# Projections of two attentions whose bf16 terms are read out of PSUM, with TensorE subtracting each term, and mask rows loaded from GpSimd's queue

## The chip, the core and the metric

The kernel runs on one core of a Trainium2 chip. A core has TensorE (matrix products into PSUM), VectorE, ScalarE, GpSimd, SyncE and DMA queues. In the profile these are PE (PEld for its weight loads), DVE, ACT, POOL and SP; a "q" behind a name is the engine's sequencer or its DMA queue. The metric is the device time of one execution in microseconds, lower is better; the time before is the median of three runs.

## The reference

A chain of four layers, each with an attention-like part and a second part, on one sequence of 2048 tokens with 128 features. The change touches the projections of the attentions of layers 0 and 3. Layer 0, in short:

```
h = layernorm(x) * (1 + scale) + shift
q = einsum('sd,hdk->hsk', h, W_query); k = ...W_key; v = ...W_val     # 16 heads of 8
p = softmax(q k^T / sqrt(8)); x = x + gate * (p v) W_out
```

Layer 3 projects in the same way and then runs two attentions on the result: a local one, each query over the 32 latest keys (that is what the mask rows are for), and a remote one over 64 pooled latent keys, with sigmoid gates computed from `q` that mix the two.

## The kernel before, in words

All of it is one program; stages follow each other, and each `Block` is a stage at whose end all engines meet. Tokens stand in 4 chunks of 512 (`NC4`, `c4`) or 16 tiles of 128 (`NT`, `c1`).

Scores need almost full fp32 precision, and fp32 matmuls are slow; so `q` and `k` are each written as a sum of three bf16 terms (`qp[0..2]`, `kp[0..2]`: high, middle, low), and the attention multiplies pairs of terms in bf16. `stage_project_parts` (used as `l0proj` and `l3proj`) makes these terms. TensorE multiplies `q`'s four chunks and `k`'s four into eight PSUM banks (L459), then the values tile by tile into banks that ScalarE has read (L464). ScalarE reads each chunk twice (L473): once as fp32 (`q` or `k`), once as bf16 (the high term). Then `rest_parts` (L419 to L421) works on whole operands in SBUF: rest = full - high, middle = bf16(rest), low = rest - middle. VectorE does `q` and the first 1280 columns of `k`, GpSimd the other 768. ScalarE copies the values into `V_aug` with 16 small activations (L479), and GpSimd has filled the rest of `V_aug` with two memsets (L494, L495).

In layer 0 the next stage gathers rows of the terms with DMAs from three queues (L585) ahead of its first scores. In layer 3 SyncE stores the six terms in DRAM (L452), three when `q` is through and three when `k` is; the latent stage's SyncE waits for all six (`stored`) and loads two groups of heads from there (L2166). Meanwhile the latent stage runs the remote attention on TensorE, VectorE, ScalarE and GpSimd: query projection (L2253), pooled keys and values (L2257), gates from `q` (L2261), then a loop over 16 tiles that starts with a reduction on VectorE (L2369). The local attention follows (L2489 on).

The local attention's operands `Q[b]` and `K[b]` hold 72 mask rows at the top, the same for every head of a group of four and for every group. Before, SyncE loads them for one head of buffer 0 ahead of layer 3's normalisation (L2176), VectorE copies them to the other heads of buffer 0 at the start of `l3proj` (`first_masks`), and to buffer 1 inside the latent stage (L2183); ScalarE copies them to buffer 2 at the start of the local stage (L2548). TensorE waits for the copies before a group's first scores.

## Time and profile before

| | us |
|---|---|
| median of 3 runs | 1798.97 |
| lowest and highest | 1798.73, 1800.34 |
| profiled execution, whole | 1805.37 |
| its span | 1803.6 |
| TensorE busy | 1262.4 (70%) |
| VectorE busy | 1327.3 (74%) |
| ScalarE busy | 880.1 (49%) |
| GpSimd busy | 247.4 (14%) |

All times in the rows are us from the start of the span, unless marked ns. A busy share is an average over stages with different limits, so the rows are read stage by stage: which engine ends last, and what the idle time ahead of an instruction waited for. [...] An fp32 matmul over 512 columns shows as two instructions. A DMA's row is the time of its issue, not of its data.

### The profile page before, as it was taken

Reading aid. Unit: us, or ns where it says so; the run is one execution under the profiler, and the core shown is the slowest. Engines: PE = TensorE matmul, PEld = TensorE weight load, DVE = VectorE, ACT = ScalarE, POOL = GpSimd, SP = SyncE. Lnnn points to the kernel's source line nnn. Section 1 sums busy time; section 2 is a strip of 40 time slices with the busy share of each in tenths; the row PEclk is TensorE's granted clock in tenths of the full one; section 3 lists DMA queues with packets and bytes.
Section 4 is the critical chain, followed back from the end, with each engine's and each line's share of the span. In section 5 each row is a group of like instructions: output and inputs, shape, how many; then the busy total and the mean of one; then the engine's idle time right before and its main releaser. Section 6 shows DMA issues by size and latency. Waiting matters only on the chain. (4 is left out here: it accounts for less than half of the span.)

```text
span 1803.6 us, 29594 instructions
## 1 busy us (share of the span) xinstructions
PE 1262.4 (70%) x10571; PEld 623.9 (35%) x10572; DVE 1327.3 (74%) x3499; ACT 880.1 (49%) x1680; POOL 247.4 (14%) x274
## 2 busy tenths in 40 slices
PE   5799999999999997557973633140316789823777
PEld 3122222222222224446962421120114346622445
DVE  5899999999999933375447236959697678577772
ACT  4079999999999995221210213040003355511543
POOL 4000000000000000013310332030003221000123
PEclk7589999999999998667995666575656798955677
DMA  1101000010000000000004431000001411021000
GB/s 55 49 3 29 27 20 20 23 28 26 20 20 25 15 2 15 1 28 1 1 1 180 117 71 31 0 1 1 0 0 38 140 30 48 4 99 51 21 19 28
DMA packets 43087, 58.05 MB, mean 32 GB/s; under 512 B 11978, under 2 KB 33549, under 8 KB 42542
## 3 DMA queue, kind: packets, MB, share of 16 engines
q1 hardware_dynamic: 37709, 49.43, 9.2%
q0 software_dynamic: 3968, 6.01, 1.3%
q8 instruction: 84, 1.38, 0.3%
q10 hardware_dynamic: 1264, 0.72, 0.2%
q14 instruction: 62, 0.51, 0.1%
HBM read 29.29 MB, written 13.63 MB: 24 GB/s over the span
## 5 line engine op out<-in xcount | busy, mean ns | idle before, releaser
L724 ACT ACTIVATE l0att_probs<-l0att_ps_sv 128x512 f32<-128x512 f32 x1024 | 555.7, 596 | 84.4 <-PE l0att_ps_sv L694 72.5
L761 DVE TENSOR_REDUCE l0att_half_negmax<-l0att_ps_m 128x1 f32<-128x1024 f32 x480 | 546.9, 1212 | 5.5 <-PE l0att_ps_m L633 5.5
L663 PE MATMUL l0att_ps_sv<-l0att_probs,l_V_aug 128*32 128x256 f32 x4096 | 330.8, 392 | 5.3 <-ACT l0att_pv_sb L715 5.3
L694 PE MATMUL l0att_ps_sv<-l_Q,l_K 51*128 51x512 bf16 x1024 | 200.6, 388 | 3.5 <-DMA l_Q<-l0att_nm_rows 1.1
L633 PE MATMUL l0att_ps_m<-l_K,l_Q 48*128 48x512 bf16 x960 | 185.8, 384 | 11.1 <-DVE l0att_half_negmax L761 7.1
L663 PEld LDWEIGHTS l0att_ps_sv<-l0att_probs,l_V_aug 128*32 128x32 f32 x4096 | 83.2, 108 | 198.8 <-issue 104.3
L694 PEld LDWEIGHTS l0att_ps_sv<-l_Q,l_K 51*128 51x128 bf16 x1024 | 49.5, 92 | 217.4 <-ACT l0att_probs L724 203.8
L350 PE MATMUL ada_ps<-ident_sb,xn 128*128 128x128 f32 x112 | 31.5, 449 | 87.2 <-DVE xn L338 86.7
L413 POOL CAST l0att_nm<-l0att_negmax 128x16 bf16<-128x16 f32 x16 | 3.1, 196 | 513.1 <-DVE l0att_negmax L737 513.1
L2554 ACT ACTIVATE l3loc_probs<-l3loc_ps_s 128x320 f32<-128x320 f32 x128 | 48.9, 435 | 36.0 <-PE l3loc_ps_s L2533 35.3
L2030 PE MATMUL l2spk_ps<-l_X,l_spikes_l_w2T 128*128 128x512 f32 x32 | 16.6, 683 | 68.2 <-DVE l_X L2054 68.2
L1833 DVE SCALAR_TENSOR_TENSOR l2spk_lif_v<-l2spk_U 128x64 f32<-128x64 f32 (+1 forms) x368 | 60.1, 204 | 0.0
L633 PEld LDWEIGHTS l0att_ps_m<-l_K,l_Q 48*128 48x128 bf16 x960 | 47.1, 95 | 28.3 <-DVE l0att_half_negmax L761 18.9
L2582 DVE TENSOR_REDUCE l3loc_negmax<-l3loc_ps_m 128x2 f32<-128x320 f32 x128 | 53.5, 481 | 4.0 <-PE l3loc_ps_m L2489 3.9
L350 PEld LDWEIGHTS ada_ps<-ident_sb,xn 128*128 128x128 f32 x112 | 20.6, 193 | 100.8 <-DVE xn L338 96.0
L1899 PE MATMUL l2mix_ps<-l_mix_l_wrkvo,l2mix_X 128*128 128x128 f32 x32 | 8.3, 441 | 62.7 <-DVE l2mix_X L1944 62.7
L2960 ACT ACTIVATE l3exp_passed<-l3f_experts_l_places,l3exp_neg_rank 128x257 bf16<-128x257 f32 x112 | 47.2, 499 | 0.0
L2044 ACT ACTIVATE l2spk_U<-l2spk_ps,l2spk_half_b 128x512 f32<-128x512 f32 x4 | 3.8, 1096 | 82.8 <-PE l2spk_ps L2030 82.8
L1731 DVE TENSOR_TENSOR l1exp_y<-l1exp_ps_y,mod_rows 64x512 f32<-64x512 f32 x24 | 16.4, 683 | 35.4 <-PE l1exp_ps_y L1700 35.4
L1325 POOL TENSOR_TENSOR l1chunk_C<-l1chunk_A,l_chunks_masks 128x2048 f32<-128x2048 f32 x7 | 31.6, 4527 | 69.4 <-DVE l1chunk_A L1347 40.6
L1362 DVE TENSOR_TENSOR l1chunk_T<-l1chunk_T,l1chunk_ps_t 128x512 f32<-128x512 f32 x20 | 13.8, 688 | 34.5 <-PE l1chunk_ps_x L1279 34.5
L1336 ACT ACTIVATE l1chunk_Y<-l1chunk_ps_y 128x512 f32<-128x512 f32 x24 | 14.3, 597 | 47.9 <-PE l1chunk_ps_y L1294 47.9
(591 smaller groups left out, 2361.9 us busy)
## 6 DMA issues: line engine op xcount, KB each, us to landing
l_Q<-l_qp SPq DMA_DIRECT2D x188, 32.0 KB
l_K<-l_kp SPq DMA_DIRECT2D x188, 32.0 KB
l1ffn_W<-in_l_expert_w_dram SPq DMA_DIRECT2D x1, 4096.0 KB
l3f_experts_l_w<-in_l_w_dram SPq DMA_DIRECT2D x2, 2048.0 KB
l_sorted_in<-l1ffn_zeros SPq DMA_DIRECT2D x1, 3072.0 KB
l1exp_rows<-l_sorted_in SPq DMA_DIRECT2D x6, 512.0 KB, 8.4
l_sorted_out<-l1exp_y SPq DMA_DIRECT2D x6, 512.0 KB, 4.7
l_Q<-l_q_parts SPq DMA_DIRECT2D x18, 128.0 KB
```

Of the source, the lines that this page charges most:

```text
L350: mm = pe.transpose(ps[:, t // 4, c1(t % 4)], normed[:, t, :], g.ident[:])
L633: mm = pe.matmul(dst[:, i * BANK:(i + 1) * BANK], Q[at, h % HEAD_BUFS, c1(t)], K[at, h % HEAD_BUFS, c4(2 * half + i)], start=True, stop=True)
L663: mm = pe.matmul(ps_v[32 * c:32 * c + 32, cols], V_aug[:, kt, h, :], probs[:, kt % 2, c, cols], start=(kt == 0 and part == 0), stop=(kt == ...
L694: pe.matmul(ps_s[:, (n + i) % 3, :], K[at, h % HEAD_BUFS, c1(kt)], Q[at, h % HEAD_BUFS, c4(2 * pair + i)], start=True, stop=True).then_inc ...
L724: act.activation(probs[:, kt % 2, c, :], ps_s[:, n % 3, :], ACT.Exp).then_inc(expd, 1)
L761: dve.tensor_reduce(half_negmax[:, h % 2, t, half:half + 1], src, AX_X, ALU.max, negate=True).then_inc(m_read, 1)
L1325: pool.tensor_tensor(C[:, l % 2, :, :], A[:], mask(l, NT), ALU.mult).then_inc(c_ready, 1)
L1833: link.mark(dve.scalar_tensor_tensor(v[:, half], U[:, t, half], 1.0, U[:, t, half], ALU.is_lt, ALU.mult))
L2030: mm = pe.matmul(ps[:, j, :], w2[:, f, :], X[:, f, c4(j)], start=(f == 0), stop=(f == 3))
L2554: act.activation(probs[:, n % 3, 2 * half:2 * half + 2, :].rearrange("p h c -> p (h c)"), ps_s[:, u % SCORE_BUFS, 0:2 * SPAN], ACT.Exp).th ...
L2582: dve.tensor_reduce(negmax[:, 2 * half:2 * half + 2, t], heads2(src[:, 0:2 * SPAN]), AX_X, ALU.max, negate=True).then_inc(m_read, 1)
L2960: ins = act.activation(passed[:, e % 2, t, :], place_row[:], ACT.Sign, bias=neg_rank[:, e, t:t + 1])
```

## The change

`stage_project_parts` is rewritten. A chunk stays in its PSUM bank: ScalarE reads it as bf16 (the high term), TensorE adds minus that term (`minus`, a bf16 identity times -1, as weights, `start=False`) to the bank, VectorE reads what is left as bf16 (middle), TensorE subtracts that too, and VectorE (even chunks) or ScalarE (odd chunks) reads the low term. The three steps of a chunk lie two chunks apart in the instruction order. `k` comes first, then `q`; the factor 8**-0.5 goes into the query weights (one ScalarE activation) and not into the reads. The fp32 `q` is written in layer 3 alone, the fp32 `k` nowhere. SyncE's stores wait for one term each. The values are read 512 columns at a time. GpSimd has no subtractions.

The mask rows of buffers 0 and 1 are each loaded whole, for four heads, by two DMAs from GpSimd's queue inside `l3proj` (`beside`, after the memsets). The two SyncE loads and VectorE's copies of both buffers go. ScalarE's copy to buffer 2 waits for buffer 0's DMAs.

```
-def stage_project_parts(nc, loads, w_name, g, name, V_aug, q, qp, kp, drams=(), stored=None, first=None):
-
-
-
-    POOL_COLS = slice(1280, S)
+def stage_project_parts(nc, loads, w_name, g, name, V_aug, qp, kp, q=None, drams=(), stored=None, beside=None):
+
+
+    CHUNKS = 2 * NC4
     with Stage(nc, name) as st:
         w = loads[w_name]
-        k = st.sb("k", [P, S])
-        rest = st.sb("rest", [P, S])
-        pool_rest = st.sb("pool_rest", [P, POOL_COLS.stop - POOL_COLS.start])
-        ps = st.ps("ps", [P, 8, BANK])
-        chunk_done = st.sem("chunk_done")
-        chunk_read = st.sem("chunk_read")
+        minus = loads["minus16"]
+        ps = st.ps("ps", [P, CHUNKS, BANK])
+        scaled = st.sem("scaled")
+        full_done = st.sem("full_done")
+        high_read = st.sem("high_read")
+        rest_done = st.sem("rest_done")
+        middle_read = st.sem("middle_read")
+        last_done = st.sem("last_done")
+        low_read = [st.sem("even_low_read"), st.sem("odd_low_read")]
         v_done = st.sem("v_done")
         v_filled = st.sem("v_filled")
-        pool_parts_done = st.sem("pool_parts_done")
-        pool_chain = st.sem("pool_chain")
-        parts_done = st.sem("parts_done")
-        chain = st.sem("chain")
+
+        def term(n, i):
+            return (kp, qp)[n // NC4][i][:, c4(n % NC4)]
+
         with st.block() as block:
 
             @block.sync
             def _(sp):
-                for n, (parts, dram) in enumerate(zip((qp, kp), drams)):
-                    sp.wait_ge(parts_done, n + 1)
-                    if n == 1:
-                        sp.wait_ge(pool_parts_done, 1)
-                    for i in range(3):
-                        sp.dma_start(dram[i], parts[i][:]).then_inc(stored, 16)
+                for m, (parts, dram) in enumerate(zip((kp, qp), drams)):
+                    read = NC4 * (m + 1)
+                    sp.wait_ge(high_read, read)
+                    sp.dma_start(dram[0], parts[0][:]).then_inc(stored, 16)
+                    sp.wait_ge(middle_read, read)
+                    sp.dma_start(dram[1], parts[1][:]).then_inc(stored, 16)
+                    for done in low_read:
+                        sp.wait_ge(done, read // 2)
+                    sp.dma_start(dram[2], parts[2][:]).then_inc(stored, 16)
 
             @block.tensor
             def _(pe):
                 pe.wait_ge(loads.done, loads.all)
-                for m in range(2):
-                    for j in range(NC4):
-                        pe.matmul(ps[:, 4 * m + j, :], w[:, m, :], g.hT[:, c4(j)], start=True,
-                                  stop=True).then_inc(chunk_done, 1)
-                for t in range(NT):
-                    if t % 4 == 0:
-                        pe.wait_ge(chunk_read, t // 4 + 1)
-                    mm = pe.matmul(ps[:, t // 4, c1(t % 4)], g.hT[:, c1(t)], w[:, 2, :], start=True, stop=True)
-                    if t % 4 == 3:
+                for s in range(CHUNKS + 4):
+                    if s < CHUNKS:
+                        if s == NC4:
+                            pe.wait_ge(scaled, 1)
+                        pe.matmul(ps[:, s, :], w[:, 1 - s // NC4, :], g.hT[:, c4(s % NC4)], start=True, stop=True,
+                                  skip_group_check=True).then_inc(full_done, 1)
+                    if 2 <= s < CHUNKS + 2:
+                        n = s - 2
+                        pe.wait_ge(high_read, n + 1)
+                        pe.matmul(ps[:, n, :], minus[:], term(n, 0), start=False, stop=True,
+                                  skip_group_check=True).then_inc(rest_done, 1)
+                    if s >= 4:
+                        n = s - 4
+                        pe.wait_ge(middle_read, n + 1)
+                        pe.matmul(ps[:, n, :], minus[:], term(n, 1), start=False, stop=True,
+                                  skip_group_check=True).then_inc(last_done, 1)
+                    if s >= CHUNKS:
+                        j = s - CHUNKS
+                        pe.wait_ge(low_read[j % 2], j // 2 + 1)
+                        for t in range(4 * j, 4 * j + 4):
+                            mm = pe.matmul(ps[:, j, c1(t % 4)], g.hT[:, c1(t)], w[:, 2, :], start=True, stop=True)
                         mm.then_inc(v_done, 1)
 
             @block.scalar
             def _(act):
-                for n in range(2 * NC4):
-                    act.wait_ge(chunk_done, n + 1)
-                    for dst in (q, qp[0]) if n < NC4 else (k, kp[0]):
-                        ins = act.activation(dst[:, c4(n % NC4)], ps[:, n, :], ACT.Identity,
-                                             scale=L0_K ** -0.5 if n < NC4 else 1.0)
-                    ins.then_inc(chunk_read, 1)
-                for j in range(NC4):
-                    act.wait_ge(v_done, j + 1)
-                    for t in range(4):
-                        act.activation(V_aug[:, 4 * j + t, :, 0:L0_K],
-                                       ps[:, j, c1(t)].rearrange("p (h k) -> p h k", h=L0_H), ACT.Identity)
+                act.wait_ge(loads.done, loads.all)
+                act.activation(w[:, 0, :], w[:, 0, :], ACT.Identity, scale=L0_K ** -0.5).then_inc(scaled, 1)
+                for s in range(CHUNKS + 4):
+                    if s < CHUNKS:
+                        act.wait_ge(full_done, s + 1)
+                        if q is not None and s >= NC4:
+                            act.activation(q[:, c4(s - NC4)], ps[:, s, :], ACT.Identity)
+                        act.activation(term(s, 0), ps[:, s, :], ACT.Identity).then_inc(high_read, 1)
+                    n = s - 4
+                    if n >= 0 and n % 2 == 1:
+                        act.wait_ge(last_done, n + 1)
+                        act.activation(term(n, 2), ps[:, n, :], ACT.Identity).then_inc(low_read[1], 1)
+                    j = s - CHUNKS
+                    if j >= 0:
+                        act.wait_ge(v_done, j + 1)
+                        act.activation(V_aug[:, 4 * j:4 * j + 4, :, 0:L0_K],
+                                       ps[:, j, :].rearrange("p (t h k) -> p t h k", t=4, h=L0_H), ACT.Identity)
 
             @block.vector
             def _(dve):
-                link = Chain(dve, chain)
-                if first is not None:
-                    first(dve)
-                for n, (parts, full, cols) in enumerate(((qp, q, slice(0, S)), (kp, k, slice(0, POOL_COLS.start)))):
-                    dve.wait_ge(chunk_read, NC4 * (n + 1))
-                    rest_parts(link, dve, [p[:, cols] for p in parts], rest[:, cols], full[:, cols], parts_done)
-                    dve.wait_ge(parts_done, n + 1)
+                for s in range(CHUNKS + 2):
+                    if s < CHUNKS:
+                        dve.wait_ge(rest_done, s + 1)
+                        dve.tensor_copy(term(s, 1), ps[:, s, :]).then_inc(middle_read, 1)
+                    n = s - 2
+                    if n >= 0 and n % 2 == 0:
+                        dve.wait_ge(last_done, n + 1)
+                        dve.tensor_copy(term(n, 2), ps[:, n, :]).then_inc(low_read[0], 1)
 
             @block.gpsimd
             def _(pool):
                 pool.memset(V_aug[:, :, :, L0_K + 1:], 0.0).then_inc(v_filled, 1)
                 pool.memset(V_aug[:, :, :, L0_K:L0_K + 1], 1.0).then_inc(v_filled, 1)
-                pool.wait_ge(chunk_read, 2 * NC4)
-                rest_parts(Chain(pool, pool_chain), pool, [p[:, POOL_COLS] for p in kp], pool_rest[:], k[:, POOL_COLS],
-                           pool_parts_done)
-                pool.wait_ge(pool_parts_done, 1)
+                if beside is not None:
+                    beside(pool)
                 pool.wait_ge(v_filled, 2)
...
-def load_mask_rows(sp, d, Q, K, placed):
+def load_mask_rows(eng, d, Q, K, buf, placed):
     for operand, name in ((Q, "local_mask_q"), (K, "local_mask_k")):
-        sp.dma_start(operand[0][0:MASK_ROWS, 0, :], d[name]).then_inc(placed, 16)
+        eng.dma_start(operand[buf][0:MASK_ROWS],
+                      bcast(d[name].unsqueeze(1), MASK_ROWS, GROUP, S + WINDOW)).then_inc(placed, 16)
...
-                for operand in (Q, K):
-                    copy_mask_rows(dve.tensor_copy, operand, 1, mask_copied)
...
-                            pe.wait_ge(mask_copied[grp % GROUP_BUFS], 2)
+                            if grp % GROUP_BUFS < 2:
+                                pe.wait_ge(mask_placed[grp % GROUP_BUFS], 16 * 2)
+                            else:
+                                pe.wait_ge(mask_copied, 2)
...
+                act.wait_ge(mask_placed[0], 16 * 2)
                 for operand in (Q, K):
-                    copy_mask_rows(lambda out, in_: act.activation(out, in_, ACT.Identity), operand, 2, mask_copied[2])
+                    act.activation(operand[2][0:MASK_ROWS], operand[0][0:MASK_ROWS], ACT.Identity)\
+                       .then_inc(mask_copied, 1)
...
-        load_mask_rows(nc.sync, d, Q, K, mask_placed)
...
+            def load_masks(pool):
+                for b in range(2):
+                    load_mask_rows(pool, d, Q, K, b, mask_placed[b])
```

## Rows read from the trace of the kernel before

**Rows 1.** Timeline, layer-0 projection: start us, length us, engine, line, operation, [idle before <-releaser].
```profile
20.64 10.16 PE L459 MATMUL l0proj_ps<-hT,l_parts_l_wqkv 128*128 128x512 f32 x16 [1.18 <-PEq L326]
...
28.52 2.29 DVE L419 TENSOR_TENSOR l0proj_rest<-l0q_q,l_qp 128x2048 f32<-128x2048 f32 x1 [9.59 <-ACT l_qp L473]
...
30.64 3.73 PE L464 MATMUL l0proj_ps<-l_parts_l_wqkv,hT 128*128 128x128 f32 x32
...
31.71 0.70 ACT L473 ACTIVATE l_kp<-l0proj_ps 128x512 bf16<-128x512 f32 x1
...
32.19 3.01 ACT L479 ACTIVATE l_V_aug<-l0proj_ps 128x128 f32<-128x128 f32 x16
...
38.65 2.81 DVE L421 TENSOR_TENSOR l_kp<-l0proj_rest,l_kp 128x1280 bf16<-128x1280 f32 x1
...
42.02 0.73 SPq L585 DMA_DIRECT2D l_Q<-l_qp  x1
```

**Rows 2.** Windows, layer-0 projection: length, engines' busy us, PEclk, DMA share, GB/s.
```profile
26.00:27.50 1.50, 1.50 (x4) 0.64 (x3) 0.00 (x0) 1.18 (x3) 0.09 (x1) 0.74 0.00 0
```

**Rows 3.** Timeline of TensorE: fp32 weight loads, then a bf16 matmul and its follower.
```profile
28.07 0.19 PEld L459 LDWEIGHTS l0proj_ps<-hT,l_parts_l_wqkv 128*128 128x128 f32 x1 [0.24 <-issue]
...
28.50 0.19 PEld L459 LDWEIGHTS l0proj_ps<-hT,l_parts_l_wqkv 128*128 128x128 f32 x1 [0.24 <-issue]
...
1445.15 0.38 PE L2275 MATMUL l3lat_ps_a<-l_latent_lat_causal,l_latent_ident 128*128 128x512 bf16 x1
...
1445.46 1.12 PE L2277 MATMUL l3lat_ps_a<-l3lat_gk,l3lat_gqT 64*128 64x512 f32 x2
```

**Rows 4.** Timeline, layer-3 projection and start of the latent stage.
```profile
1385.19 5.01 POOL L494 MEMSET l_V_aug<- 128x5888 f32 x1 [4.58 <-POOLq L326]
...
1390.14 0.56 POOL L495 MEMSET l_V_aug<- 128x256 f32 x1
...
1402.15 2.81 DVE L421 TENSOR_TENSOR l3q_kp<-l3proj_rest,l3q_kp 128x1280 bf16<-128x1280 f32 x1
...
1405.82 0.78 SPq L452 DMA_DIRECT2D l_k_parts<-l3q_kp  x1
...
1407.12 6.34 PE L2253 MATMUL l3lat_ps_a<-hT,l_latent_l_wg 128*64 128x512 f32 x8 [9.49 <-PEq L443]
...
1407.41 2.28 DVE L2354 TENSOR_REDUCE l3lat_pooled<-hT 128x64 f32<-128x2048 f32 x1
...
1413.62 3.76 PE L2261 MATMUL l3lat_ps_r<-l3lat_gate_m,l3q_q 128*128 128x32 f32 x32
...
1417.17 2.31 DVE L2183 COPY l_K<-l_K 72x8320 bf16<-72x8320 bf16 x1
...
1420.16 0.69 DVE L2369 TENSOR_REDUCE l3lat_top<-l3lat_ps_a 128x8 f32<-128x512 f32 x1 [0.68 <-PE l3lat_ps_a L2277]
```

**Rows 5.** Windows, layer-3 projection and start of the latent stage.
```profile
1388.50:1390.00 1.50, 1.50 (x4) 0.57 (x3) 1.50 (x2) 1.05 (x3) 1.50 (x1) 0.93 0.00 0
...
1402.00:1403.50 1.50, 0.00 (x0) 0.00 (x0) 1.47 (x2) 0.00 (x0) 1.50 (x1) 0.62 0.46 178
...
1412.50:1414.00 1.50, 1.50 (x10) 0.77 (x9) 0.27 (x1) 1.09 (x2) 0.00 (x0) 0.96 0.47 145
```

**Rows 6.** Groups by line: busy us, mean ns of one | idle before, releaser.
```profile
L2798 POOL DMA_INDIRECT out_dram<-l3exp_rows,l3exp_ids x16 | 17.8, 1110 | 31.1 <-DVE l3exp_rows L3026 28.7 <-issue 2.4
...
L2571 DVE COPY l3loc_pv_sb<-l3loc_ps_v 128x512 f32<-128x512 f32 x16 | 11.0, 685 | 11.8 <-PE l3loc_ps_v L2516 11.8
...
L2469 POOL DMA_DIRECT2D l_Q<-l3loc_nm_rows x12 | 7.3, 613 | 57.6 <-DVE l3loc_nm_rows L2588 57.4 <-issue 0.2
```

**Rows 7.** Windows, ahead of the layer-3 projection and inside the latent stage.
```profile
1382.50:1384.00 1.50, 1.50 (x7) 0.91 (x5) 1.01 (x4) 1.09 (x2) 0.00 (x0) 0.50 0.68 163
...
1440.00:1450.00 10.00, 8.62 (x46) 5.02 (x45) 7.76 (x16) 3.57 (x6) 3.31 (x4) 1.00 0.01 2
```

**Rows 8.** Timeline, first matmul of the local attention.
```profile
1476.43 0.57 PE L2489 MATMUL l3loc_ps_m<-l_K,l_Q 120*128 120x160 bf16 x6 [0.98 <-PEq L2241]
```

37 lines of the change are left out of this document (13 added, 24 removed).

## The prediction

> **What bounds the kernel now.** On one core the question is which engine ends each stretch last. I read the timeline of the two projection stages, then the granted clock over the same stretches, then the start of the stage behind each.
>
> Layer 0: TensorE runs from 20.64 us to 34.37 us, ScalarE copies the values until 35.20, and VectorE, which has waited 9.59 us for the fourth `qp` chunk, then subtracts and casts alone until 41.46; the next stage's first DMA starts 0.56 us later, at 42.02 [rows 1]. So for seven microseconds VectorE alone sets the end.
>
> Layer 3 has the same shape: VectorE ends at 1404.96, SyncE then issues the last stores until 1406.60, and the latent stage begins at 1407.12 [rows 4]. [...] In the latent stage TensorE is the path: VectorE's first reduction waits 0.68 us for it [rows 4].
>
> **The change, part by part.** *VectorE's and GpSimd's subtractions go.* TensorE adds minus one times each bf16 term to the chunk still in PSUM, so a chunk passes matmul, ScalarE copy, matmul, VectorE copy, matmul, last copy, with a lead of two chunks between steps. TensorE becomes the engine that ends last. [...]
> - eight fp32 chunks of two instructions each, 0.43 us apart at the high clock [rows 3]: 16 x 0.43 = 6.88 us;
> - sixteen bf16 subtractions. A bf16 matmul of this shape, followed by an fp32 one, holds TensorE 0.31 us [rows 3]. No row shows two in a row; I bound one by half an fp32 instruction, 0.21 us (an estimate), below, and by 0.31 above. Ten of the sixteen are followed by an fp32 matmul: I take 10 x 0.31 + 6 x 0.21 = 4.36 us; bounds 3.36 and 4.96;
> - the values, as before: 3.73 us [rows 1].
>
> Sum 14.97 us, bounds 13.97 and 15.57. The stage starts at the low clock, and each microsecond there does half the work. In layer 0 the clock rose at 26.78 (in the window 26.0 to 27.5 its mean is 0.74 [rows 2]), 6.14 us after the start, which adds 3.07; in layer 3 it rose at about 1388.6 [rows 5], 3.4 us after the start, which adds 1.7. I keep both times, since TensorE is as busy from the start as before. The old chain also pays half of any such delay (its `qp` chunks come from the same matmuls), so another moment of the rise moves both kernels alike.
>
> *Layer 0:* 20.64 + 14.97 + 3.07 = 38.68 for TensorE. Behind its last matmul come handoff and last copy: 34.37 to 35.20 before, 0.83 us [rows 1]. End 39.51 against 41.46: **1.95 us won**, bounds 1.35 and 2.95. The loads behind it, up to the first score matmul, are unchanged.
>
> *The covers:* ScalarE has at most 20 copies (scaling the weights, 8 high terms, 4 times `q` in layer 3, 4 low terms, 4 value copies), at the longest 0.70 us [rows 1] 14 us, within TensorE's 16.7 to 18. VectorE has 12 copies out of PSUM at 0.685 us [rows 6], 8.2 us. Both cost nothing while they keep within the lead; uncovered, ScalarE is the first to count (rival C). The scaling of the query weights is awaited at the fifth chunk, long after it. `minus16` is one more load of 32 KB on SyncE's queue, behind the weights and ahead of the whole normalisation: nothing.
>
> *Layer 3:* 1385.2 + 14.97 + 1.7 = 1401.87 for TensorE, 1402.7 with the last value copy. On SyncE the six stores now go out one by one as terms complete; only that of the last low term is left at the end. That term is read before the last values, about 1402.0, and an issue takes up to 0.78 us [rows 4]: 1402.8. Before: 1406.60. **3.8 us won**, bounds 3.2 and 4.8.
>
> *The mask rows.* Two SyncE DMAs ahead of the stage, two copies on VectorE ahead of its subtractions and two inside the latent stage go. The latter end at 1419.48, before VectorE waits for TensorE [rows 4]: removed alone they are worth nothing. If the earlier TensorE of the next paragraph met them, they would cost most of their 4.6 us; the change takes them away. In their place GpSimd issues four DMAs behind its two memsets, from 1390.70 on [rows 4]. The trace has no issue of this size. The nearest rows: 0.61 us for a direct DMA of three rows, 1.11 us for an indirect one of 128 [rows 6]. One of the new DMAs has 72 x 4 = 288 rows: by the step between these rows 0.61 + 285 x 0.004 = 1.75 us, by proportion 288/128 x 1.11 = 2.5 us. I take 1.75, since part of an indirect issue does not grow with rows: four end at 1397.7, by the other at 1400.7, both before 1402.8, so nothing on the path; above 3.0 us each they would be (rival D). Queued behind them on GpSimd is nothing until the latent stage's first scaling.
>
> Their data, four times 72 x 4 x 4160 B, is 4.79 MB and shares the DMA engines with the stores and group loads. At 163 GB/s, the rate just ahead of the stage [rows 7], 29 us. The DMA engines are quiet from 1440 on (share 0.01 [rows 7]) and the local attention asks at 1476.43 [rows 8]: 36 us apart, and still some 28 when that stage starts earlier. I count nothing.
>
> *The latent stage.* It now starts 1.4 us after TensorE's last matmul, not 9.49. I expect the clock to stay high. Then its eight first instructions take 8 x 0.43 = 3.44 us and the second group 0.3: 3.74 us to L2261 instead of 6.50 (1407.12 to 1413.62 [rows 4]). The pooling on VectorE, done 2.8 us after the start [rows 4], is still ahead. **2.75 us won**; bounds 0 (clock low) and 2.75.
>
> Total 1.95 + 3.8 + 2.75 = **8.5 us**. The profiled execution takes 1805.37 us (span 1803.6 and 1.77 around it), 0.36% above the median of 1798.97: it becomes 1796.9, and the median 1790.5.
>
> **The rivals.** *B: the clock falls between the stages.* For it: the gap of 9.49 us did bring it down [rows 4, 5]. Against it: in the projection it stayed high for some 4.7 us after the last matmul, at 1397.63 (1407.12 less 9.49), more than the new gap. The 2.75 us are lost: 1793.2. If it is low in L2261 too (3.76 us before), up to that much more: 1797. [...]
>
> *C: handoffs set the pace.* If each subtraction holds TensorE for a handoff of 0.2 us (0.83 less a copy of about 0.6 [rows 1]), that is 16 x 0.2 = 3.2 us a stage and 6.4 in both: 1796.9. Against it: the lead of two chunks is about 2.7 us, and a handoff with two copies needs 1.5.
>
> *D, the other side: GpSimd's issues hold the stage.* The stage ends only when GpSimd is through. If an issue has to wait for room until data has moved, four last as long as their data: at 163 GB/s until 1420.1 instead of 1406.6, 13.5 us lost, and the latent stage starts cold as before; less layer 0's 1.95 that is 1810.5. It shows from 3.0 us an issue and is slower than before from 4.45 (1390.70 + 4 x 4.45 = 1408.5, 1.95 past 1406.6). Against it: the GpSimd issues that the trace has take 0.61 and 1.11 us on average [rows 6]. [...]
>
> **How the numbers follow.** Forecast 0.52; B 0.20; C 0.12; D 0.08; something that I don't see (rounding that differs and moves the repeats of the layer-2 loop, an added DMA delay) 0.08. About 0.2%, 3.6 us, is what a measurement of this kernel can tell from no change. Forecast, B and a quarter of C are faster by more: 0.75. The rest of C, a quarter of D and half of the unseen are within: 0.15. The rest is slower: 0.10. The range: below, the low bounds of both stages, 2.0 us more won, and 1.5 for what the clock does elsewhere, 1787; above, the colder B and C, 1798.
>
> **What would show it.** Right: no VectorE tensor_tensor in either projection, TensorE without waits there and ending near 38.7; the latent stage's first matmul near 1401.4 on the new time axis, its pitch 0.43 us; four GpSimd issues under 2 us each. Wrong: TensorE waiting on ScalarE or VectorE at the subtractions (C); a pitch of 0.86 us in L2253's place (B); GpSimd last at the stage's end (D); a clock that rises much later in either projection, at half a microsecond for each; the local attention waiting for mask rows.

## The result and the profile after

The changed kernel takes 1790.23 us (median of 9 runs, 1786.16 to 1794.85) against 1798.79 us (9 runs of before, 1797.22 to 1800.34): 8.56 us less, a ratio of 0.9949, 95% interval [0.9939, 0.9959]. Run again beside two groups of experiments it gave 0.9960 [0.9947, 0.9974] and 0.9963 [0.9951, 0.9975], 6.7 to 8.2 us by the medians. The forecast was 8.5 us. Its parts fared less well: both projections gave more than was forecast, and the latent stage gave much less.

The profiled execution takes 1793.06 us (span 1791.1), 12.3 us less than that of before. Stages that the change does not touch differ between the two as well. From the first routing matmul of layer 0's feed-forward to layer 1's first projection matmul it is 4.7 us shorter (69.43 instead of 74.14); the run of the mask rows alone, below, has the same 69.43 there with both projections old. From the local attention's first matmul to the end it is 3.1 us longer (330.24 instead of 327.17); the kernel with layer 0 alone changed has 330.95 there, that with the mask rows alone 327.05. Both differences belong to the executions that were profiled, not to the change. So I read the change from its own stages.

**Layer 0's projection.** TensorE's timeline (start, length, engine, line, operation, count, [idle before <- releaser]), then the end of the stage on ScalarE and SyncE:

```profile
20.85 4.42 PE L466 MATMUL l0proj_ps<-hT,l_parts_l_wqkv 128*128 128x512 f32 x6 [1.18 <-PEq L326]
25.11 0.38 PE L471 MATMUL l0proj_ps<-l_kp,l_parts_minus 128*128 128x512 bf16 x1
25.32 1.02 PE L466 MATMUL l0proj_ps<-hT,l_parts_l_wqkv 128*128 128x512 f32 x2
...
27.25 0.38 PE L471 MATMUL l0proj_ps<-l_kp,l_parts_minus 128*128 128x512 bf16 x1
27.47 0.38 PE L476 MATMUL l0proj_ps<-l_kp,l_parts_minus 128*128 128x512 bf16 x1
27.69 1.02 PE L466 MATMUL l0proj_ps<-hT,l_parts_l_wqkv 128*128 128x512 f32 x2
...
35.52 1.05 PE L482 MATMUL l0proj_ps<-l_parts_l_wqkv,hT 128*128 128x128 f32 x8
```

```profile
36.62 0.60 ACT L502 ACTIVATE l_V_aug<-l0proj_ps 128x512 f32<-128x512 f32 x1
```

```profile
37.52 0.74 SPq L607 DMA_DIRECT2D l_Q<-l_qp  x1
```

A line's length is not what TensorE pays: the subtraction at 27.25 is 0.38 us long, and the next one starts 0.22 behind it. So I count from one start to the next. A subtraction costs 0.21 or 0.22 us, whether the next matmul is bf16 (27.25 to 27.47) or fp32 (25.11 to 25.32, 27.47 to 27.69). No line of the stage behind the first carries idle time. The stage, from its first matmul to the next stage's first DMA, takes 16.67 us instead of 21.38 [rows 1]. The granted clock reads 0.50 or 1.00 in every window without a change of it, in the profiles of all fourteen runs; these are the low and the high clock here and in the prediction, and a value between them says how the window is shared out. In the kernel before, two weight loads of layer 0's fp32 instructions and windows around them (length, busy us of PE, PEld, DVE, ACT, POOL, granted clock, DMA share, GB/s) show what each is worth:

```profile
22.48 0.34 PEld L459 LDWEIGHTS l0proj_ps<-hT,l_parts_l_wqkv 128*128 128x128 f32 x1 [0.52 <-issue]
23.34 0.34 PEld L459 LDWEIGHTS l0proj_ps<-hT,l_parts_l_wqkv 128*128 128x128 f32 x1 [0.52 <-issue]
```

```profile
22.49:26.59 4.10, 4.10 (x6) 1.68 (x5) 0.00 (x0) 2.62 (x5) 3.60 (x2) 0.50 0.00 0
27.21:30.64 3.43, 3.43 (x9) 1.52 (x8) 2.12 (x1) 3.25 (x8) 0.00 (x0) 1.00 0.00 0
```

From one fp32 instruction of 512 columns to the next it is 0.86 us at 0.50 and 0.43 at 1.00 (28.07 to 28.50 [rows 3]): a microsecond at the low clock does half the work. An fp32 chunk is two such instructions (eight chunks stand as x16 [rows 1]), 0.86 us at the high clock where a bf16 matmul of the same width takes 0.21 to 0.22. The windows of the changed kernel put the clock's rise close to 24:

```profile
20.00:24.00 4.00, 3.15 (x4) 1.51 (x5) 0.00 (x0) 1.40 (x3) 3.19 (x1) 0.50 0.00 0
24.00:26.00 2.00, 2.00 (x6) 0.77 (x5) 0.48 (x1) 1.20 (x2) 2.00 (x2) 0.98 0.00 0
```

The mean of 0.98 from 24 to 26 means 0.08 us at the low clock: the rise comes at about 24.1, 3.25 us after the start, where it came 6.14 us after the start before [rows 2]. That earlier rise alone is worth (6.14 - 3.25) / 2 = 1.45 us. At an equal rise the stage is 4.71 - 1.45 = 3.3 us shorter. The runs below bear this out. In ten profiles with the new projection and no zero matmuls, this stage takes 15.06 us plus half of its time at the low clock (0 to 4.9 us), to within 0.03 us. With the old one it takes 20.75 and 21.28 us where the clock rises 4.65 and 5.95 us after the start (layer 3 alone, mask rows alone). By the same reckoning the new one is 3.2 to 3.4 us shorter each time.

**Layer 3's projection and the latent stage.** TensorE, then VectorE's wait for its first scores, GpSimd's four issues, ScalarE's last value copy, and SyncE's last store and first group load:

```profile
1390.64 1.05 PE L482 MATMUL l3proj_ps<-l_parts_l_wqkv,hT 128*128 128x128 f32 x8
1392.68 3.62 PE L2266 MATMUL l3lat_ps_a<-hT,l_latent_l_wg 128*64 128x512 f32 x8 [0.98 <-PEq L445]
1396.13 0.39 PE L2270 MATMUL l3lat_ps_t<-l3lat_pooled,l_latent_l_wg 128*64 128x64 f32 x4
1396.46 4.15 PE L2274 MATMUL l3lat_ps_r<-l3lat_gate_m,l3q_q 128*128 128x32 f32 x32
1400.54 2.07 PE L2279 MATMUL l3lat_ps_r<-l_latent_l_r_out,l3lat_gv 64*128 64x128 f32 x8
1402.54 0.61 PE L2288 MATMUL l3lat_ps_a<-l_latent_lat_causal,l_latent_ident 128*128 128x512 bf16 x1
1403.08 2.07 PE L2290 MATMUL l3lat_ps_a<-l3lat_gk,l3lat_gqT 64*128 64x512 f32 x2
```

```profile
1405.19 0.69 DVE L2380 TENSOR_REDUCE l3lat_top<-l3lat_ps_a 128x8 f32<-128x512 f32 x1 [7.34 <-PE l3lat_ps_a L2290]
```

```profile
1381.30 0.90 POOL L2196 DMA_DIRECT2D l_Q<-in_local_mask_q_dram  x1
1382.20 0.76 POOL L2196 DMA_DIRECT2D l_K<-in_local_mask_k_dram  x1
1382.93 0.72 POOL L2196 DMA_DIRECT2D l_Q<-in_local_mask_q_dram  x1
1383.64 0.71 POOL L2196 DMA_DIRECT2D l_K<-in_local_mask_k_dram  x1
```

```profile
1391.73 0.60 ACT L502 ACTIVATE l_V_aug<-l3proj_ps 128x512 f32<-128x512 f32 x1
```

```profile
1391.79 0.32 SPq L457 DMA_DIRECT2D l_q_parts<-l3q_qp  x1
...
1408.48 0.74 SPq L2186 DMA_DIRECT2D l_Q<-l_q_parts  x1
```

The projection starts at 1375.99 on this axis, so it takes 16.69 us to the latent stage's first matmul, 5.2 less than the 21.89 of before (1385.23 to 1407.12 [rows 4]); some 0.15 of this is a clock that rose 3.2 us after the start instead of 3.5. The latent stage starts warm, as forecast: 3.78 us to the gate products (1392.68 to 1396.46) instead of 6.50. But those products then take 4.08 us, the four products for R behind them 2.00 us, and VectorE gets its first scores 12.51 us after the stage's start; before, it was 13.04 (1407.12 to 1420.16 [rows 4]). Of 2.72 us won at the gate products, 0.53 are left at the first reduction. The windows show why, here and in a second profile of the same program:

```profile
1396.40:1400.00 3.60, 3.60 (x34) 3.54 (x31) 1.28 (x2) 1.81 (x2) 0.00 (x0) 0.95 1.04 305
1400.00:1417.00 17.00, 16.08 (x39) 7.77 (x40) 7.92 (x14) 5.97 (x9) 2.08 (x2) 0.51 0.82 222
```

```profile
1393.20:1396.00 2.80, 2.80 (x27) 2.79 (x26) 1.28 (x2) 1.76 (x2) 0.00 (x0) 1.00 1.02 385
1396.00:1420.00 24.00, 23.08 (x62) 12.03 (x62) 10.68 (x20) 7.09 (x11) 4.05 (x4) 0.51 0.72 197
```

The clock falls from 1.00 to 0.50 while TensorE is busy with the gate products, 3.2 us after their start in the first profile and 3.1 in the second, and stays there for 17 us in the first and 24 in the second. In the kernel before, whose gate products began at 1413.62 [rows 4], it held through them and was then low for 14 us:

```profile
1413.60:1419.00 5.40, 5.40 (x44) 4.99 (x43) 5.27 (x4) 2.87 (x4) 0.00 (x0) 1.00 0.48 132
1419.00:1433.00 14.00, 13.09 (x29) 5.36 (x29) 8.69 (x16) 4.87 (x8) 3.06 (x3) 0.52 0.51 137
```

In all, the latent stage of before spends some 19 us at the low clock, 5.5 ahead of the gate products (from 1407.12 to the rise at 1412.6 [rows 4, 5]) and 14 behind them; that of after spends 17 or 24, all of it behind their start. Half of the difference is about what the stage as a whole wins or loses.

The mask data take the DMA engines (a share of 1.04 in the first window of after above): the group loads start 16.4 us after the last store's issue ends, where it was 4.1 before. SyncE's wait ahead of them, 15.9 us and 3.6 before, ends with the landing of a store. The row of a DMA is its issue: those of the four mask loads last 0.71 to 0.90 us, and their data landed 18.9 us (`l_Q`) and 24.6 us (`l_K`) after the issue, by the medians. Nobody waits for the group loads; the local attention's first matmul waits 0.98 us, as before [rows 8]:

```profile
1460.86 0.57 PE L2504 MATMUL l3loc_ps_m<-l_K,l_Q 120*128 120x160 bf16 x6 [0.98 <-PEq L2254]
```

The stages by layer 3's profiles, all from TensorE's starts (projection: its first matmul to the latent stage's; to gates: from there to the first gate product; gates: from there to the first product for R; first reduction and whole stage: from the latent stage's first matmul to VectorE's first reduction and to the local attention's first matmul):

| kernel | projection | to gates | gates | first reduction | latent stage |
|---|---|---|---|---|---|
| before | 21.89 | 6.50 | 3.69 | 13.04 | 69.31 |
| layer 0 alone | 21.73 | 6.41 | 3.69 | 13.03 | 69.22 |
| mask rows alone | 21.53 | 6.67 | 3.68 | 13.03 | 69.64 |
| after, first | 16.69 | 3.78 | 4.08 | 12.51 | 68.18 |
| after, second | 16.60 | 3.78 | 4.16 | 12.59 | 71.36 |
| after, third | 16.68 | 3.78 | 4.08 | 12.51 | 68.16 |
| layer 3 alone | 16.83 | 3.78 | 3.95 | 12.38 | 68.24 |

The latent stage with a warm start takes either 68.2 us, 1.1 less than before, or 71.4, 2.05 more. That may account for part of the 8.7 us over which the changed kernel's runs spread; only profiled executions show the form, so this is not shown. Two expectations below speak of 67.2 and 70.4 us: that is the same stage without the 0.98 us of waiting at its end.

### The profile page after: what moved, and what is told of

It reads as the page before. It is cut to its first block and busy times, and to the rows that moved or that the text cites. A ratio compares the mean times of both kernels' runs of the same rounds, so it can differ in the third digit from the quotient of the medians.

```text
span 1791.1 us, 29631 instructions
## 1 busy us (share of the span) xinstructions
PE 1263.3 (71%) x10601; PEld 624.3 (35%) x10604; DVE 1307.2 (73%) x3507; ACT 878.9 (49%) x1654; POOL 235.7 (13%) x272
## 5 line engine op out<-in xcount | busy, mean ns | idle before, releaser
L1751 DVE TENSOR_TENSOR l1exp_y<-l1exp_ps_y,mod_rows 64x512 f32<-64x512 f32 x24 | 16.4, 683 | 35.4 <-PE l1exp_ps_y L1720 35.4
## 6 DMA issues: line engine op xcount, KB each, us to landing
l_Q<-in_local_mask_q_dram POOLq DMA_DIRECT2D x2, 1170.0 KB, 18.9
```

## The experiments

**One layer at a time.** The first kernel takes the new projection in layer 0 only and keeps the old function and the old mask rows in layer 3; the second does the reverse.

```diff
# layer 0 alone
-            stage_project_parts(nc, for_parts, "l0_wqkv", g, "l0proj", V_aug, q, qp, kp)
+        stage_project_parts_new(nc, for_parts, "l0_wqkv", g, "l0proj", V_aug, qp, kp)
# layer 3 alone
-            stage_project_parts(nc, for_parts, "l3_wqkv", g, "l3proj", V_aug, q, qp, kp,
-                                (q_parts, k_parts), stored, first_masks)
+            stage_project_parts(nc, for_parts, "l3_wqkv", g, "l3proj", V_aug, qp, kp, q, (k_parts, q_parts), stored,
+                                load_masks)
```

> The new projection in layer 0 alone; layer 3 and its mask rows as before. My theory now: TensorE's matmul after a bf16 subtraction starts 0.21 us later whatever comes next, so the stage's TensorE work is 14.0 us and not 14.97; with the clock rising as early in both kernels, the stage shortens by about 3.3 us, VectorE subtracts nothing in it, and nothing downstream gives it back: 3.3 us faster than before (2.0 to 4.5), a ratio near 0.9982. By the sum of the prediction: 1.95 us faster (1.35 to 2.95). Rival, the handoffs pace TensorE (C): TensorE waits at its subtractions and the stage ends as late as before: 0, within 1 us.

Measured: ratio 0.9971 [0.9959, 0.9984], that is 5.2 us less (2.9 to 7.4); by the medians 1796.35 against 1799.78, 3.4 us. The 3.3 us lie inside; the prediction's 1.95 lie outside, and its upper bound of 2.95 just inside. Layer 3's rows are those of before (table).

> The new projection and the new mask rows in layer 3 alone; layer 0 as before. My theory now: the stage shortens by about 4.8 us and the latent stage starts warm, which wins 2.7 us up to its second group of matmuls, but the clock then falls in the 32-column gate matmuls and gives some 2 us of that back: 5 to 6 us faster than before, a ratio of 0.9967 to 0.9972. By the prediction's sum: 3.8 + 2.75 = 6.55 us. Rival B, the clock is low from the latent stage's first matmul: 3.8 to 4.8. Rival D, GpSimd's issues hold the stage: slower than before. The saved times of the first two runs should add up to that of the whole change, 8.56 us, if the two stages don't act on each other.

Measured: 0.9981 [0.9967, 0.9995], 3.4 us less (0.9 to 5.9); by the medians 1796.69, 3.1 us. That is below the 5 to 6 expected, though the interval reaches them. The latent stage starts warm here too (3.78 us to the gate products), so rival B does not hold. The profile has 5.1 us from the projection and 1.1 from the latent stage; in its longer form, which this profile did not meet, the sum would be 5.1 - 2.05 = 3.0. Both halves together, 5.2 + 3.4 = 8.6 us by the ratios and 6.5 by the medians, make up the whole.

**The mask rows.** The third kernel keeps both old projections and only moves the mask rows (VectorE's four copies go); the fourth is the changed kernel with buffer 1's rows copied by VectorE in the latent stage again, while GpSimd loads buffer 0 alone.

```diff
# mask rows alone (GpSimd, in the old projection)
                 pool.memset(V_aug[:, :, :, L0_K:L0_K + 1], 1.0).then_inc(v_filled, 1)
+                if beside is not None:
+                    beside(pool)
                 pool.wait_ge(chunk_read, 2 * NC4)
...
# copies again (VectorE, latent stage of the changed kernel)
+                dve.wait_ge(mask_placed[0], 16 * 2)
+                for operand in (Q, K):
+                    dve.tensor_copy(operand[1][0:MASK_ROWS], operand[0][0:MASK_ROWS]).then_inc(mask_placed[1], 16)
```

> Both projections as before, only the mask rows moved: four loads from GpSimd's queue behind its two memsets, no copies on VectorE. My theory: no difference (within 1 us). VectorE's two copies ahead of its subtractions end at 1391.94 in the trace of before, where the fourth chunk that it needs is read at 1392.0; the two in the latent stage end before it waits for TensorE; GpSimd's four issues (0.7 to 0.9 us each in the trace of after) fit into the 5.3 us in which it waits for the last chunk. The data crowd the stores, so the group loads start later (some 20 us behind the last store instead of 4), which nobody waits for. Rival: the four issues push GpSimd's own subtractions or the stores' crowding reaches the local attention: slower by 1 to 5 us. Rival: the removal of VectorE's copies was worth part of the change: faster by up to 4.6 us.

Measured: 0.9997 [0.9984, 1.0011]: no difference. In its latent stage the two copies are gone, and VectorE waits longer for the same moment, 13.03 us after the stage's start as before:

```profile
1410.69 0.67 DVE L2354 TENSOR_TENSOR l3lat_gv<-l3lat_ps_t,l_latent_head_rows 64x512 f32<-64x512 f32 x1
1416.34 0.69 DVE L2362 TENSOR_REDUCE l3lat_top<-l3lat_ps_a 128x8 f32<-128x512 f32 x1 [4.97 <-PE l3lat_ps_a L2272]
```

Its group loads start at 1419.67, 16.9 us behind the last store's issue, which ends at 1402.79, so it is the mask data that delay them, and again nothing waits. The mask part of the change is worth nothing by itself.

> The changed kernel, but the mask rows of buffer 1 are copied by VectorE in the latent stage from buffer 0 (two copies of 2.3 us, behind the two products L2372), and GpSimd issues two loads instead of four. By the prediction's sentence, the copies meet the earlier TensorE and cost most of 4.6 us: 2.5 to 4.6 us slower than the changed kernel, 4 to 6 us faster than before. By what the trace of after shows (VectorE waits 7.34 us for its first scores behind those products): the copies are still hidden, no difference from the changed kernel, within 1 us, some 8.5 us faster than before. The group loads should start several microseconds sooner behind the last store, since half of the mask data is gone.

Measured: 0.9940 [0.9923, 0.9958], median 1789.07: not slower than the changed kernel. Its VectorE timeline:

```profile
1392.42 0.67 DVE L2372 TENSOR_TENSOR l3lat_gv<-l3lat_ps_t,l_latent_head_rows 64x512 f32<-64x512 f32 x1
1395.93 2.32 DVE L2377 COPY l_Q<-l_Q 72x8320 bf16<-72x8320 bf16 x1 [2.84 <-DMA l_K<-in_local_mask_k_dram]
1398.18 2.32 DVE L2377 COPY l_K<-l_K 72x8320 bf16<-72x8320 bf16 x1
1400.41 0.68 DVE L2383 TENSOR_REDUCE l3lat_top<-l3lat_ps_a 128x8 f32<-128x512 f32 x1
```

The copies wait 2.84 us for the mask rows, and the first reduction still comes 12.48 us after the stage's start (1387.93), as in the changed kernel; there is no idle time left ahead of it, so the cover is just used up. TensorE's low clock (0.50 from 7.0 us after the stage's start) provides it: where the clock held (the seven wide matmuls, below), the first scores came 11.03 us after the start, and these copies end at 12.57. With half the mask data, the group loads start 10.5 us after the last store's issue (1387.36 to 1397.84). The prediction had the copies cost most of 4.6 us if the earlier TensorE met them; its first scores came only 0.5 us earlier, and the copies cost nothing.

This run also had layer 0's projection at the high clock throughout (1.00 from 19.4 us on), and so prices it without the rise:

```profile
20.65 2.81 PE L466 MATMUL l0proj_ps<-hT,l_parts_l_wqkv 128*128 128x512 f32 x6 [1.18 <-PEq L326]
23.30 0.38 PE L471 MATMUL l0proj_ps<-l_kp,l_parts_minus 128*128 128x512 bf16 x1
...
33.71 1.05 PE L482 MATMUL l0proj_ps<-l_parts_l_wqkv,hT 128*128 128x128 f32 x8
```

Six fp32 instructions take 2.65 us here, 4.26 in the first profile. The last eight values take 0.89 us more (an earlier eight, in the first profile, start at 34.42 and their follower at 35.31), so TensorE ends at 34.60: 13.95 us of work.

**The subtraction's price, and whether TensorE has slack.** Each subtraction is followed by a matmul of the same shape whose weights are zeros; the second subtraction of a chunk has the same edit.

```diff
                         pe.matmul(ps[:, n, :], minus[:], term(n, 0), start=False, stop=True,
+                                  skip_group_check=True)
+                        pe.matmul(ps[:, n, :], zero[:], term(n, 0), start=False, stop=True,
                                   skip_group_check=True).then_inc(rest_done, 1)
...
```

> The changed kernel with one more bf16 matmul of the same shape behind each of the 16 subtractions of a stage, whose weights are zeros (it adds nothing to the sum). It prices the subtraction by itself and asks whether TensorE sets the end of both stages. Theory: each costs the 0.215 us that the traces show between a bf16 matmul and the next, TensorE has no slack, so 16 x 0.215 = 3.4 us a stage and 6.9 us in all slower than the changed kernel (6.4 to 8 with those that fall at the low clock), 1 to 2 us faster than before. Rival C, handoffs pace the stage and TensorE has slack at them: under 3 us slower than the changed kernel. Price of a switch between bf16 and fp32 (0.1 us each, as the prediction took): no more switches than before, so the same 3.4 us a stage; only a cost above it would speak for it.

Measured: median 1799.38 against 1792.48 for the changed kernel beside it, 6.9 us, and 0.9994 [0.9985, 1.0004] against before. Layer 0 ran at the high clock here too (1.00 from 19.2 us on):

```profile
20.92 2.81 PE L469 MATMUL l0proj_ps<-hT,l_parts_l_wqkv 128*128 128x512 f32 x6 [1.49 <-POOL l0proj_zero L525]
...
37.44 1.05 PE L489 MATMUL l0proj_ps<-l_parts_l_wqkv,hT 128*128 128x128 f32 x8
```

From first matmul to the last line's start it takes 16.52 us instead of 13.06: 3.46 for sixteen matmuls, 0.216 each. All of it reaches the end, since the stage up to the next stage's first DMA takes 18.52 us instead of 15.06: TensorE has no slack, and handoffs do not pace the stage (rival C). In layer 3 the projection takes 19.98 us instead of 16.6 to 16.7.

**The gap ahead of the latent stage.** GpSimd clears a scratch tile twice behind TensorE's last matmul of layer 3's projection, which holds the stage.

```diff
                 pool.wait_ge(v_filled, 2)
+                if scratch is not None:
+                    pool.wait_ge(v_done, NC4)
+                    for i in range(2):
+                        pool.memset(scratch[:], 0.0).then_inc(held, 1)
+                        pool.wait_ge(held, i + 1)
```

> The changed kernel, with the end of layer 3's projection held back: behind TensorE's last matmul GpSimd clears a scratch tile twice (some 4 us each by the 5.01 us for 5888 columns in the trace), so that TensorE idles some 8 to 9 us ahead of the latent stage, as it did in the kernel before. It asks what the gap alone does to the clock. Theory: the clock falls in the gap, the latent stage's first group of matmuls takes 6.5 us again up to the gate matmuls instead of 3.8, and the gate matmuls then run at the high clock (3.7 instead of 4.1 us): the whole is 8 to 9 us slower than the changed kernel, near the time of before. Rival, the warm start has another cause than the short gap (the layer's busier TensorE ahead of it): the first group still takes 3.8 us.

Measured: median 1802.56, 10.1 us above the changed kernel beside it; 1.0011 [1.0000, 1.0021] against before. TensorE, and the windows of the gap and behind it:

```profile
1398.35 5.03 PE L2273 MATMUL l3lat_ps_a<-hT,l_latent_l_wg 128*64 128x512 f32 x8 [8.51 <-PEq L447]
...
1403.54 3.76 PE L2281 MATMUL l3lat_ps_r<-l3lat_gate_m,l3q_q 128*128 128x32 f32 x32
```

```profile
1394.00:1398.00 4.00, 0.00 (x0) 0.00 (x0) 0.00 (x0) 0.00 (x0) 3.90 (x1) 0.55 1.04 314
1398.00:1401.00 3.00, 2.65 (x4) 0.82 (x5) 2.62 (x4) 0.59 (x1) 0.00 (x0) 0.50 1.04 364
1401.00:1403.50 2.50, 2.50 (x10) 0.96 (x8) 0.14 (x1) 1.26 (x3) 0.00 (x0) 0.96 1.06 293
```

The gap alone brings the clock down, at 1394.4, 4.5 us into it, and the gate products then run at the high clock (3.69 us), as expected. The cold start costs less here than expected, 5.19 us to the gate products instead of 6.5, since the clock rises 2.8 us after the stage's start and not 5.5. By the rows this kernel loses 7.5 us in the projection and has a latent stage of 69.68 us; the measured 10.1 us are 1 to 2 more than the 8 to 9 expected, which I leave open.

**The order of the latent stage.** The first two scores go ahead of the products for R.

```diff
                 pe.wait_ge(gkv_ready, 2)
-                for c in range(4):
-                    mm = pe.matmul(ps_r[:, 1, c1(c)], gv[:, 2 * c:2 * c + 2, :].rearrange("p h n -> p (h n)"),
-                                   r_out[:], start=True, stop=True)
-                mm.then_inc(r_done, 1)
...
                 score(0)
                 score(1)
+                for c in range(4):
+                    mm = pe.matmul(ps_r[:, 1, c1(c)], gv[:, 2 * c:2 * c + 2, :].rearrange("p h n -> p (h n)"),
+                                   r_out[:], start=True, stop=True)
+                mm.then_inc(r_done, 1)
...
                         act.activation(probs[:, t % PROBS], sc[:, t % 2], ACT.Exp).then_inc(expd, 1)
+                    if t == 0:
+                        act.wait_ge(r_done, 1)
+                        act.activation(R[:].rearrange("p c f -> p (c f)"), ps_r[:, 1, :], ACT.Identity).then_inc(r_copied, 1)
```

> The changed kernel, with the latent stage's matmuls reordered: the first two tiles' scores are issued ahead of the four products for R (L2279), and ScalarE copies R behind its first exponential. It follows the 7.34 us for which VectorE waits for its first scores. Theory: the first reduction comes 1.1 to 2.1 us earlier (the time of L2279 at the high or the low clock) and the stage ends that much earlier: 1 to 2 us faster than the changed kernel. Rival, the tiles behind it are paced by TensorE at the low clock, so the head start is used up before the clock rises: 0, within 0.5 us.

Measured: 0.9949 [0.9936, 0.9963], median 1790.47 against 1792.48 beside it. The first reduction comes 10.45 us after the stage's start, 2.1 us sooner, and the stage takes 67.52 us. The clock falls all the same, 3.1 us after the start of the gate products (1393.12):

```profile
1396.00:1402.10 6.10, 6.10 (x15) 2.66 (x15) 1.38 (x2) 2.51 (x3) 0.00 (x0) 0.52 1.05 321
```

The earlier reduction is there; two microseconds between the medians, with runs that overlap (1784.74 to 1791.02 against 1790.28 to 1794.11), are not told from none.

> The changed kernel once more, for a second profile of the same program. Theory: its stages with the same instructions take times that differ between executions by where the clock rises and falls, and by nothing else. Layer 0's projection should take TensorE 13.95 us plus half of what it spends at the low clock; the feed-forward of layer 0 and the local attention may move by 2 to 3 us each against the first profile. Median about 8.5 us faster than before, executions spread over some 9 us. Rival, the spread comes from the transfers (mask rows, stores): then stages differ at equal clock.

Measured: median 1792.48, 0.9960 [0.9947, 0.9974]. Its latent stage has the longer form (71.36), its layer 0 takes 16.81 us, the first profile's 16.67 and half of the 0.28 us by which the clock rises later. So the two differ by the clock, as expected, in the stages read here.

**What brings the clock down.** Seven, and fourteen, matmuls of 512 columns among the gate products; they add nothing to the result. The edit shown is that with seven; the other kernel has such a matmul at every `t` from 2 on.

```diff
                 for t in range(NT):
+                    if t >= 2 and t % 2 == 0:
+                        if t == 2:
+                            pe.wait_ge(gq_copied, NC4)
+                        pe.matmul(ps_a[:, 3, :], ident16[:], bcast(causal[:, t:t + 1, :], P, LAT_H, LATENTS),
+                                  start=True, stop=True)
                     mm = pe.matmul(ps_r[:, 0, 2 * L3_H * t:2 * L3_H * (t + 1)], q[:, c1(t)],
```

> The changed kernel with seven extra bf16 matmuls of 512 columns among the sixteen gate products (32 columns each) of the latent stage; they write a PSUM bank that a score overwrites later and add nothing to the result. It asks whether the fall of the clock comes from what TensorE does in the gate products: in the three profiles of the stage that starts warm (the changed kernel twice, layer 3 alone) the clock falls 3.0 to 3.5 us after their start, and stays low for 17 or 24 us. Theory: with the wide matmuls between them the clock stays high; the gate products then take 3.7 + 7 x 0.215 = 5.2 us instead of 4.1, L2279 1.1 instead of 2.1, the first scores 1.76 instead of 2.65, and the slow stretch is gone: the stage takes 2 to 4 us less than the 67.2 us of its shorter form, so 2 to 4 us faster than the changed kernel, a ratio of 0.992 to 0.994 to before. Rival, the clock falls at a time that these products don't set (the gap ahead of the stage): it falls as before, 3.0 to 3.5 us after the start, and the kernel is 0 to 2.5 us slower than the changed kernel.

Measured: median 1785.82, 0.9913 [0.9894, 0.9933] against before, a little better than expected, though the interval takes in 0.992 to 0.993. The windows of the latent stage and VectorE's first reduction:

```profile
1393.80:1398.50 4.70, 4.70 (x41) 4.46 (x39) 1.28 (x2) 1.79 (x2) 0.00 (x0) 1.00 1.02 387
1398.50:1407.00 8.50, 6.41 (x24) 2.91 (x24) 5.56 (x10) 4.16 (x6) 1.13 (x2) 1.00 1.02 221
1407.00:1411.00 4.00, 4.00 (x15) 2.56 (x13) 2.24 (x5) 1.81 (x4) 1.35 (x2) 0.57 0.52 156
1411.00:1424.00 13.00, 11.58 (x62) 6.99 (x62) 9.84 (x21) 4.69 (x8) 4.20 (x5) 1.00 0.52 137
```

```profile
1401.09 0.69 DVE L2385 TENSOR_REDUCE l3lat_top<-l3lat_ps_a 128x8 f32<-128x512 f32 x1 [5.87 <-PE l3lat_ps_a L2295]
```

The clock stays high through the gate products and the first scores; the low stretch of 17 or 24 us has shrunk to about 3.4. The DMA share is the same 1.02 as in the second profile above, so the mask data do not bring the clock down by themselves. The seven extra matmuls cost 1 us on the gate products (4.68 instead of 3.69), the first reduction comes at 11.03, and the stage takes 64.59 us instead of 68.2 or 71.4.

> The same with fourteen extra matmuls, one ahead of each gate product from the third on: twice the dose. Theory: the clock stays high; the gate products take 3.7 + 14 x 0.215 = 6.7 us, 1.5 us more than with seven; 0.5 to 2.5 us faster than the changed kernel. If seven do not keep the clock and fourteen do, the share of wide matmuls decides; if neither does, the rival holds: 1 to 4 us slower than the changed kernel.

Measured: median 1787.57, 0.9931 [0.9915, 0.9948]. The gate products take 5.62 us, not the 6.7 expected, and the stage 67.14: the clock holds there too. By the profile the second seven cost 2.5 us of the stage: 0.9 in the gate products, and the later low stretch lasts some 6.9 us instead of 3.4:

```profile
1406.00:1414.00 8.00, 7.76 (x22) 4.04 (x22) 3.60 (x8) 2.23 (x4) 2.27 (x3) 0.57 0.55 145
```

The runs do not tell seven from fourteen.

> The last two edits to the latent stage together: the first two tiles' scores ahead of the products for R, and seven wide matmuls among the gate products. Theory: the clock stays high in the gate products and the first scores come 1.1 us earlier still (the time of L2279 at the high clock): the latent stage takes 62 to 64 us, the kernel is 4 to 6 us faster than the changed kernel beside it and 12 to 15 us faster than before. Rival, with the products for R moved between scores and the first turn the clock falls there instead: 1 to 3 us faster than the changed kernel only.

Measured: median 1785.77, 0.9922 [0.9909, 0.9935], against 1793.26 for the changed kernel beside it: 7.5 us faster than that, more than the 4 to 6 expected, and 14.2 faster than before. The gate products with both scores take 7.24 us at the high clock, the first reduction comes at 9.84 and the stage takes 63.84 us, 0.75 less than with the seven matmuls alone. Of these kernels, the one with the seven matmuls and this one are the fastest; no run tells them apart.

> The changed kernel a third time, on the same chip as the run before, to compare with it directly, and for a third profile. Theory: the latent stage has its clock fall 3.0 to 3.5 us after the start of the gate products again and takes 67.2 or 70.4 us; the median lies 7 to 9 us below before.

Measured: median 1793.26 (1787.01 to 1797.88, 12 runs), 0.9963 [0.9951, 0.9975]; gates 4.08, latent stage 68.16, layer 0 at the high clock from the start (1.00 from 18.9 us on; 15.06 us to the next stage's first DMA).

## Why the prediction came out, step by step

*What bounds the kernel.* Right: with VectorE's subtractions gone, TensorE and ScalarE's copy of its last values end both stages, with no slack (the zero matmuls: 6.9 us for 32 of them).

*TensorE's work, 14.97 us.* Mis-sized: 13.95 at the high clock, the low bound. The step that failed is "10 x 0.31": I read 0.31 us from a bf16 matmul with an fp32 one behind it [rows 3] as the price of that succession. Here the same succession takes 0.21, so those 0.31 us belong to that place in the latent stage; what makes them is not shown. The count was off too: nine of the sixteen are followed by an fp32 matmul, not ten (0.1 us). The half instruction of 0.21, my estimate for two bf16 matmuls in a row, holds for all sixteen: at the high clock the next start comes 0.2158 us behind a subtraction, in the mean over the profiles with the new projection. Sixteen are 3.45 us instead of 4.36, and the sum would have been 14.06, near the 13.95 measured.

*The clock's rise.* I kept 6.14 us for layer 0. It differs from execution to execution of the same program: 3.25 in the first profile of after, ahead of the start in the third. As I said, it moves both kernels alike (the old projection's 20.75 to 21.38 us above); it is why one pair of profiles overstates or understates the change.

*Layer 0, 1.95 us.* 3.3 at an equal rise: 1.0 in TensorE's work, 0.9 of it the subtractions, and 0.26 in the handoff (0.30 us from the last copy to the next DMA, 0.56 before). A miss that I had put at nothing: the loads behind it take 6.1 to 6.3 us to the first score in eleven profiles with the new projection, and 6.8 in three with the old. What shortens them was not tried.

*Layer 3, 3.8 us.* 5.2: TensorE ends 1.1 us earlier than I had it, again 1.0 of it in its work. The other 0.3 lie behind it. The last store's issue takes 0.32 us, not the 0.78 that I took from a queue with three in a row [rows 4], and ends at 1392.11; ScalarE's last value copy ends the stage, at 1392.33, and the next one begins 0.35 us behind it, where before it began 0.52 behind the store (1406.60 to 1407.12 [rows 4]). (ScalarE has 21 copies, not 20; with the cover that it has, this changes nothing.)

*The mask rows, nothing.* Right in the sum, wrong in two prices: GpSimd's issues take 0.71 to 0.90 us, not 1.75, so the step of 0.004 us a row between a direct and an indirect issue was not a price of rows (288 rows cost 0.1 to 0.3 us more than three; that a part of an indirect issue does not grow with its rows was my estimate, and no run shows it); and the copies in the latent stage would have cost nothing. The data delay the group loads by 12.3 us, inside the slack that I had counted.

*The latent stage, 2.75 us.* Here the step failed that mattered most. The warm start came, to the hundredth (2.72). I carried it through to the end of the stage as if what comes behind kept its price. But the clock fell within the gate products, where it had held through them before, and the stage takes 1.1 us less or 2.05 more than before. The gain was given back in a longer low stretch behind the start of the gate products, as the seven wide matmuls show: with that stretch cut to 3.4 us the stage takes 64.59 us.

*The rivals.* B named the right danger in the wrong place: the clock did not fall between the stages (0.98 us of idle, pitch 0.43 behind it), but in the gate products, and there it was said only as an addition. Ahead of the latent stage the clock fell in the long gaps only: in the 9.49 us of the kernel before, 4.7 us into them (at 1402.3, a mean of 0.62 from 1402.0 to 1403.5 [rows 5]), and in the 8.51 us of the held kernel, 4.5 us into them. No run has a gap there between 0.98 and 8.51 us, so none tried the 1.4 us that I forecast, and no gap explains the fall seen here, within a busy stretch. C is refuted by the zero matmuls. D is refuted by the issues: the last ends at 1384.35, 8 us ahead of the stage's end.

So that the total came out within 0.1 us is luck. It is right because errors met: 1.3 and 1.4 us too little for the projections, 0.5 for the loads put at nothing, 1.6 to 4.8 too much for the latent stage. By the rows the sum is 3.3 + 0.5 (loads) + 5.2 + 1.1 = 10.1 us, or with the longer form 3.3 + 0.5 + 5.2 - 2.05 = 7.0; the three measurements lie between 6.7 and 8.6.

Open: what in the gate products brings the clock down (the wide matmuls change more than one thing about them), why the low stretch lasts 17 or 24 us, and how often each form is met, since only profiled executions show it (the longer one in two of the seven that start warm and have no wide matmuls: the second profile and the zero matmuls).

## What to carry to other kernels

Price a matmul by the step to the next start in a stretch where it is dense, not from a place where something else may set the step. A gain from a warm clock is worth only what is left at the next engine's first result: follow it through the following matmuls, and when the clock falls among narrow ones, try wide ones between them; here seven of them, 1 us of extra work, made the stage 3.6 to 6.8 us shorter. And judge a change of this size by its own stages at equal clock, since an untouched stage differed by 4.7 us between two executions.

## What the runs showed of the hardware that I had not expected

- bf16 and fp32 matmuls of 512 columns follow each other, on different PSUM banks, without a price for the switch: 0.21 to 0.22 us for the bf16 one either way. A second bf16 one into the same bank (the zero matmuls) costs 0.216.
- TensorE's clock fell from 1.00 to 0.50 within a stretch where TensorE had no idle time, in the sixteen 32-column gate products (some 3 us after their start, in each of the seven profiles with a warm start and no wide matmuls among them), and did not with seven 512-column matmuls among them. With a cold start (before) it held through them and fell behind them, 5.8 us after their start.
- A GpSimd DMA of 288 rows (1170 KB) takes 0.71 to 0.90 us to issue; one of three rows took 0.61 [rows 6].
- With such DMAs ahead of them the stores' data land later: the group loads, which wait for the last landing, start 14.2 to 16.9 us after the last store's issue with four of them, 10.5 with two, 4.1 and 5.7 with none.
